# The first expert layer as one program: shared tiles, experts, shared tiles

**Profile.** How to read it: one execution, slowest core, us unless ns; L and a number is a source line. 1 busy time by engine, 2 the same in 40 slices (tenths; PEclk the granted TensorE clock), 3 DMA queues, 4 the chain that set the end, 5 groups by cost and what they waited for, 6 DMA issues and landing times. The chain is left out here.

```text
span 1317.7 us, 32407 instructions
## 1 busy us (share of the span) xinstructions
PE 1165.8 (88%) x9966; PEld 973.3 (74%) x9966; DVE 895.9 (68%) x2007; ACT 826.1 (63%) x2790; POOL 757.7 (58%) x673
## 2 busy tenths in 40 slices
PE   2999999999999759899068999999999999849993
PEld 1777777777777559777047899898989989849893
DVE  3777777777778556322756778787877887754555
ACT  0888888888899533223347676667666666625552
POOL 2788878888887232000646656676767676541036
PEclk9999999999999859899589999999999999969997
DMA  7911211211120214011200000000000000503356
GB/s 230 313 59 56 90 48 48 87 57 48 52 92 2 63 60 166 17 53 55 84 9 5 5 5 17 10 21 4 24 4 20 4 17 3 159 23 107 109 152 193
DMA packets 76175, 84.61 MB, mean 64 GB/s; under 512 B 7126, under 2 KB 71613, under 8 KB 75830
## 3 DMA queue, kind: packets, MB, share of 16 engines
q1 hardware_dynamic: 71478, 70.98, 17.1%
q0 software_dynamic: 4608, 12.52, 3.1%
HBM read 46.06 MB, written 37.49 MB: 63 GB/s over the span
## 5 line engine op out<-in xcount | busy, mean ns | idle before, releaser
L364 POOL TENSOR_TENSOR probs<-probs,rden 128x1024 f32<-128x1024 f32 x128 | 242.4, 1894 | 67.8 <-DVE rden L594 61.4
L527 ACT ACTIVATE probs<-ps_s,neg_max 128x256 f32<-128x256 f32 x512 | 240.3, 512 | 0.5 <-DVE neg_max L575 0.3
L1776 PE MATMUL a_ps_p<-second_parts,a_rowsT_high 128*128 128x512 f32 x512 | 174.1, 421 | 4.0 <-DVE a_sin L2010 2.5
L1714 POOL TENSOR_TENSOR a_cos<-a_cos,a_sin 128x512 f32<-128x512 f32 x96 | 124.7, 1299 | 69.1 <-DVE a_sin L2010 68.3
L575 DVE TENSOR_REDUCE neg_max<-ps_s 128x4 f32<-128x1024 f32 x128 | 155.7, 1216 | 5.4 <-PE ps_s L431 5.4
L1923 ACT ACTIVATE a_probs<-a_ps_s,a_neg_max 128x128 f32<-128x128 f32 x256 | 90.4, 365 | 106.7 <-DVE a_neg_max L2017 106.7
L431 PEld LDWEIGHTS ps_s<-ctx_split,q_split 64*128 64x128 f32 x1536 | 106.6, 191 | 49.0 <-issue 44.8
L462 PE MATMUL ps_o<-o_w,ctx_T 128*64 128x256 f32 x1024 | 138.8, 392 | 0.6 <-ACT heads L542 0.6
L431 PE MATMUL ps_s<-ctx_split,q_split 64*128 64x256 f32 x1536 | 135.5, 307 | 1.8 <-ACT probs L527 1.8
L527 ACT ACTIVATION_READ_ACCUMULATOR probs<-ps_s,neg_max 128x1 f32 x512 | 125.0, 244 | 0.0
L1724 POOL TENSOR_TENSOR a_probs<-a_probs,a_rden 128x512 f32<-128x512 f32 x64 | 66.8, 1044 | 94.5 <-DVE a_rden L2023 94.3
(11 more groups left out here) (329 smaller groups left out, 3133.1 us busy)
## 6 DMA issues: line engine op xcount, KB each, us to landing
picked_rows<-zero SPq DMA_DIRECT2D x16, 1152.0 KB, 5.1
a_rows<-picked_rows SPq DMA_DIRECT2D x46, 128.0 KB, 2.0
picked_rows<-e_y SPq DMA_DIRECT2D x46, 128.0 KB, 1.7
w<-L_ffn_W SPq DMA_DIRECT2D x4, 1408.0 KB, 11.7
ctx_twice<-ctx SPq DMA_DIRECT2D x32, 128.0 KB, 2.8
x_all<-x SPq DMA_DIRECT2D x4, 512.0 KB, 5.4
ctx_tile<-ctx SPq DMA_DIRECT2D x16, 128.0 KB, 2.1
w<-L_ffn_W SPq DMA_DIRECT2D x2, 1024.0 KB, 14.1
```

What stands on the lines that cost most here:

```text
L364: nc.gpsimd.tensor_tensor(p3, p3, rden[:, j % 4, :].unsqueeze(2).to_broadcast([P, 4, D]), ALU.mult).then_inc(probs_ready, 1)
L527: last = nc.scalar.activation(probs[:, j % 4, c, :], ps_s[:, j % 2, c, :], ACT.Exp, bias=neg_max[:, j % 4, c:c + 1], scale=1.0, accum_out= ...
L1714: nc.gpsimd.tensor_tensor(turned_cos[:, n], turned_cos[:, n], turned_sin[:, n], ALU.add).then_inc(summed_up, 1)
L1776: last = nc.tensor.matmul(ps_p[n][:], rowsT[r][:, k, source, c, :], weights[w][:, c, :], start=(m == 0), stop=(m == 5))
```

**Starting point.**

| what | us |
|---|---|
| time, median of 3 (1318.07 to 1322.08) | 1318.87 |
| the profiled execution: own time / span | 1319.49 / 1317.7 |
| busy: PE / DVE / ACT / POOL | 1165.8 / 895.9 / 826.1 / 757.7 |
| logits: first normalisation starts | 452.73 |
| ranking: starts (logits copied) | 472.75 |
| shared expert: first matmul starts | 485.29 |
| experts: first table rows asked for | 550.60 |
| experts: last result copied out of PSUM | 626.78 |
| second attention: first normalisation starts | 663.96 |

**Reference program.**

```python
def _moe(x, Wg, W1, W3, W2, sw1, sw3, sw2):
    ...
    probs = jax.nn.softmax(xt @ Wg, axis=-1)
    eidx = jnp.argmax(probs, axis=-1)
    gate = jnp.take_along_axis(probs, eidx[:, None], 1)[:, 0]
    oh = jax.nn.one_hot(eidx, E, dtype=jnp.int32)
    pos = (jnp.cumsum(oh, axis=0) * oh).sum(-1) - 1
    keep = pos < C
    flat = jnp.where(keep, eidx * C + pos, E * C)
    xd = jnp.zeros((E * C, d), x.dtype).at[flat].set(xt, mode='drop')
    ...
    h = jax.nn.silu(jnp.einsum('ecd,edh->ech', xd, W1)) * jnp.einsum('ecd,edh->ech', xd, W3)
    oe = jnp.einsum('ech,ehd->ecd', h, W2).reshape(E * C, d)
    out = jnp.take(oe, jnp.minimum(flat, E * C - 1), axis=0)
    out = out * (gate * keep.astype(x.dtype))[:, None]
    shared = jax.nn.silu(xt @ sw1) * (xt @ sw3) @ sw2
    return (out + shared).reshape(b, sl, d)
...
x = x + _L0_ffn_ref(_layernorm(x, axis=-1), L0_ffn_Wg, L0_ffn_W1, L0_ffn_W3, L0_ffn_W2, L0_ffn_sw1, L0_ffn_sw3, L0_ffn_sw2)
x = x + _L1_xattn_ref(_layernorm(x, axis=-1), ctx_2048, L1_xattn_wq, ...)
```

**Change tried.** The programs from the logits to the next layer norm become one, `first_experts`. After the logits the engines walk 32 blocks in one pipeline: shared tiles 0 to 6, the 16 expert jobs, shared tiles 7 to 15. Tokens are ranked in two halves of 8 tiles; the second half's counts add the first half's tokens. Gathers start when the last job is stored, into six buffers, and sums and moments (`add_results`, `moments`) stand in VectorE's list at fixed blocks 27 to 33. Projection weights are split in eight pieces between blocks, into memory that used experts' weights leave free. The output weights are split in the first steps of `second_attention`. The next inverse deviation is made by Ln and Exp on ScalarE instead of Sqrt and a reciprocal. The shared expert's weights are loaded during the first attention.

```diff
+LEAD = 7
+BLOCKS = [("tile", t) for t in range(LEAD)] + [("job", n) for n in range(TILES)] + [("tile", t) for t in range(LEAD, TILES)]
+JOB_AT = LEAD
...
+GATHER_AT = [LEAD + 20 + t // 3 for t in range(TILES)]
...
+PIECE_AT = [JOB_AT + n for n in (8, 10, 12, 13, 14, 16, 17, 18)]
+PIECE_DOWN = [0, 0, 0, 0, 6, 8, 12, 14]
...
+                load_queries(sp)
+                load_rope(sp)
+                sp.wait_ge(shared_low, len(shared_pieces))
+                load_keys(sp)
+                sp.wait_ge(scattered, 16 * TILES)
+                for n in range(TILES + 3):
+                    if n < TILES:
+                        if n > 1:
+                            sp.wait_ge(rows_turned, JOB_AT + n - 1)
+                        sp.dma_start(rows[:, n % 2, :], table[n * P:(n + 1) * P, :]).then_inc(rows_ready[n % 2], 16)
+                    if n >= 3:
+                        sp.wait_ge(y_used, JOB_AT + n - 2)
+                        sp.dma_start(results.rearrange("(n p) d -> n p d", p=P)[n - 3], y[:, (n - 3) % 2, :]
+                                     ).then_inc(stored[(n - 3) % 2], 16)
...
+                pool.wait_ge(table_zeroed, 16 * TILES)
+                for t in range(TILES):
+                    if t % HALF_TILES == 0:
+                        pool.wait_ge(slots_ready, t // HALF_TILES + 1)
+                    nc.gpsimd.indirect_dma_start(out=table, out_offset=bass.IndirectOffsetOnAxis(ap=scatter_at[:, t:t + 1], axis=0),
+                                                 in_=xn_all[:, t, :], in_offset=None,
+                                                 bounds_check=SLOTS - 1, oob_is_err=False).then_inc(scattered, 16)
+
+                for k in range(2):
+                    pool.wait_ge(stored[k], 16 * TILES // 2)
+                for t in range(TILES):
+                    wait(pool, added, t - GOT0 + 1)
+                    nc.gpsimd.indirect_dma_start(out=got[:, t % GOT0, :], out_offset=None, in_=results,
+                                                 in_offset=bass.IndirectOffsetOnAxis(ap=gather_at[:, t:t + 1], axis=0),
+                                                 bounds_check=SLOTS - 1, oob_is_err=False).then_inc(gathered[t % GOT0], 16)
+
...
+                pe.wait_ge(gates_loaded, 32)
+                for t in range(TILES + 1):
+                    if t < TILES:
+                        turn_for_logits(t)
+                    if t > 0:
+                        make_logits(t - 1)
+                    if t == 12:
+                        count_tokens(0)
+                for k in range(count + 2):
+                    if k < count:
+                        turn_rows(k)
+                    if 0 <= k - 2:
+                        turn_hidden(k - 2)
+                    if 0 <= k - 1 < count:
+                        hidden(k - 1)
+                    if k == 1:
+                        count_tokens(1)
+                    if 0 <= k - 2:
+                        down(k - 2)
...
+                act.wait_ge(shared_loaded, SHARED_EXPERT_LOADED)
+                for whole, high, _ in shared_pieces:
+                    nc.scalar.copy(high, whole).then_inc(shared_high, 1)
+                for t in range(TILES):
+                    turned_for_logits(t)
+                    if t == 12:
+                        exponents(0)
+                for k in range(count + 2):
+                    if k < count:
+                        keep_rows(k)
+                    if k == 0:
+                        exponents(1)
+                    if 0 <= k - 2:
+                        keep_hidden(k - 2)
+                    if 0 <= k - 1 < count:
+                        silu(k - 1)
+                    if k in PIECE_AT:
+                        keep_high(PIECE_AT.index(k))
+                act.wait_ge(var_done, TILES)
+                nc.scalar.activation(log_variance[:], mean_var[:, :, 1:2], ACT.Ln, bias=eps[:, 0:1], scale=1.0).then_inc(log_done, 1)
+                act.wait_ge(log_done, 1)
+                nc.scalar.activation(rstd[:], log_variance[:].rearrange("p t o -> p (t o)"), ACT.Exp, scale=-0.5)
...
+                def add_results(t):
+                    dve.wait_ge(gathered[t % GOT0], 16 * (t // GOT0 + 1))
+                    if GATHER_AT[t] >= position(t) + 2:
+                        dve.wait_ge(y_used, position(t) + 1)
+                    nc.vector.scalar_tensor_tensor(x_all[:, t, :], got[:, t % GOT0, :], gate[:, t:t + 1], x_all[:, t, :],
+                                                   ALU.mult, ALU.add).then_inc(added, 1)
...
+                for t in range(TILES):
+                    nc.vector.tensor_scalar(xn_all[:, t, :], x_all[:, t, :], mean_var[:, t, 0:1], column(rstd, t),
+                                            ALU.subtract, ALU.mult).then_inc(normed, 1)
...
+                choose(0)
+                place(0)
+                choose(1)
+                ready = [max(GATHER_AT[t], position(t) + 2) for t in range(TILES)]
+                measured = 0
+                for k in range(count + 2):
+                    if k < count and BLOCKS[k][0] == "tile":
+                        part_rows(k)
+                    if 0 <= k - 2 and BLOCKS[k - 2][0] == "tile":
+                        part_hidden(k - 2)
+                    if 0 <= k - 1 < count:
+                        multiply(k - 1)
+                    if 0 <= k - 2:
+                        take_y(k - 2)
+                    if k == 1:
+                        place(1)
+                    if k == JOB_AT + 4:
+                        rope_tables()
+                    if k - 1 in PIECE_AT:
+                        keep_low(PIECE_AT.index(k - 1))
+                    for t in range(TILES):
+                        if GATHER_AT[t] == k:
+                            add_results(t)
+                    for t in range(TILES):
+                        if ready[t] == k:
+                            moments(t)
+                            measured += 1
+                            dve.wait_ge(stats_done, measured)
+                            nc.vector.bn_aggr(mean_var[:, t, :], stats[:, t, :]).then_inc(var_done, 1)
...
+                    for n in range(H1 // 2):
+                        if at_step(i, j, n // 2):
+                            whole, high, _ = output_piece(n)
+                            nc.scalar.copy(high, whole).then_inc(out_high, 1)
...
+                def part_output_weights(n):
+                    whole, high, low = output_piece(n)
+                    dve.wait_ge(out_high, n + 1)
+                    nc.vector.tensor_tensor(low, whole, high, ALU.subtract).then_inc(out_low, 1)
...
+                    for n in range(H1 // 2):
+                        if at_step(i, j, n // 2 + 1):
+                            part_output_weights(n)
+                    if at_step(i, j, 16):
+                        dve.wait_ge(consts, 9)
...
+                    if at_step(i, j, 7):
+                        pe.wait_ge(out_low, H1 // 2)
```

More of the change, by code:

```diff
@@ L663 @@
 SHARED_EXPERT_LOADED = 16 * 7
[L666 to L736, removed]
@@ L752, in __call__, with tiles_upto, position, first_experts @@
         self.eng.wait_ge(self.sem, self.n)
[L755 to L766, removed]
+LEAD = 7
+BLOCKS = [("tile", t) for t in range(LEAD)] + [("job", n) for n in range(TILES)] + [("tile", t) for t in range(LEAD, TILES)]
+JOB_AT = LEAD
+HALF_TILES = TILES // 2
+GOT0 = 6
+def tiles_upto(k):
+    return sum(kind == "tile" for kind, _ in BLOCKS[:k + 1])
+def position(t):
+    return BLOCKS.index(("tile", t))
+GATHER_AT = [LEAD + 20 + t // 3 for t in range(TILES)]
+PIECE_AT = [JOB_AT + n for n in (8, 10, 12, 13, 14, 16, 17, 18)]
+PIECE_DOWN = [0, 0, 0, 0, 6, 8, 12, 14]
+def first_experts(nc, x_all, stats, mean_var, rstd, ident, gate_w, gates_loaded, shared_whole, shared_loaded, w13, w2, loaded,
+                  load_queries, load_keys, load_rope, q_w, kv_w, second_loaded, q_parts, kv_parts, angle, norms, angle_loaded,
+                  tables, mask, table, results, table_zeroed, live):
+    before = len(SPENT)
     with ExitStack() as ctx:
@@ L771, in first_routing @@
         BF = mybir.dt.bfloat16
-        wide = lambda a: a.unsqueeze(2).to_broadcast([P, TILES, E])
+        s13, s2 = shared_whole
+        shared_parts = [(s.sb(f"s13_{part}", [P, 2, 2 * HID0], F32R), s.sb(f"s2_{part}", [P, 3, D], F32R))
+                        for part in ("high", "low")]
+        xn_all = s.sb("xn_all", [P, TILES, D])
+        logit_xT = s.sb("logit_xT", [P, 2, D])
+        logits = s.sb("logits_f", [P, TILES, E])
         from_eight = s.sb("r_from_eight", [P, E])
@@ L785, in first_routing @@
         idx = s.sb("r_idx", [P, 2, TILES])
+        scatter_at = s.sb("scatter_at", [P, TILES], I32)
+        gather_at = s.sb("gather_at", [P, TILES], I32)
         ones = s.sb("r_ones", [P, P], BF)
         upto = s.sb("r_upto", [P, P], BF)
-        ps_c = s.ps("r_ps_c", [P, 512])
+        rows = s.sb("job_rows", [P, 2, D])
+        xT_at = nc.sbuf_base
```

(195 more changed lines are left out.)

552 lines of the change are left out of this document (155 added, 397 removed).

**Effect.** Faster: a run takes 3.1% less time than it did.

The changed kernel takes 1278.91 us (median of 4, 1277.58 to 1279.34) against 1318.84: a ratio of 0.969, 95% interval 0.9678 to 0.9702, so it is faster. The profiled execution has a span of 1276.8 us against 1317.7, so 40.9 us are to be found. Busy times hardly moved (PE 1164.9 us, DVE 889.2, ACT 828.1, POOL 755.1): what went is idle time.

| stretch | before, us | after, us | difference |
|---|---|---|---|
| start to the first normalisation for the logits | 452.73 | 452.44 | -0.29 |
| from there to the first hidden matmul | 34.83 | 23.88 | -10.95 |
| from there to the layer's last result leaving PSUM | 139.22 | 141.06 | +1.84 |
| from there to the second attention's first transpose | 38.87 | 3.96 | -34.91 |
| from there to the third group of transposes | 46.63 | 51.38 | +4.75 |

A forecast was written before the change was run, and what follows sets the result against it. The prediction took the kernel around the change as bound by one chain after another, not by an engine. Gains of 53 us less costs of 13 gave net about 40 us, so 1279 us, range 1267 to 1294.

The forecast's parts named there:

- ranking by halves: Ahead of the shared expert, TensorE waits 6.8 and 4.7 us for the ranking; halves hide about 9 of 11.5 us.
- Main cause: Between the experts' last matmul and the second attention's first, all but about 5 of 38.9 us idle goes: 34 us.
- One pipeline: Shared and expert tiles: one pipeline instead of two saves about 10 us of fill and drain.
- Sums and moments in the blocks: Six blocks: 2.2 to 3 us VectorE work each ahead of its subtraction, costing about 1.2 us a block, 7 us.
- First blocks, scatters, weight splits: Ranking halves in first blocks, scatters the first job awaits, projection-weight splits between blocks: together cost about 3 us.
- Output weights in the attention's opening: Second attention's opening steps: output-weight split, 8 x 0.68 us on VectorE, moves there and costs about 3 us.

**Why the prediction was right, and where its terms were off.**

The sum was 53 us of gain less 13 of cost, 1279 us; measured were 1278.91. The direction and the main mechanism held. The closeness is luck in part: the gains came out about 3 us larger than forecast, by an effect that the prediction did not name (under ranking by halves), and the costs larger by about as much.

**Main cause.** The wait of 38.9 us between the experts' last matmul and the second attention's first became one of 4.0 us. Two moves did it. The gathers, sums and moments run beside nine shared tiles: with all sixteen tiles put ahead of the jobs the wait was 30.4 us and the kernel took 1293.6 us, 14.7 more. And the splits of the projection weights run beside the jobs: put behind the last block they made the wait 11.2 us and the time 1284.1, 5.2 more. Predicted for the whole stretch: 34 us; measured: 34.9. Undone one at a time, the two moves bring back 26.4 and 7.2 us of wait, 33.6 of the 34.9.

**Ranking by halves: a smaller gain than forecast, and another beside it.** Predicted were 9 us; the stretch from the layer's first normalisation to the first hidden matmul fell from 34.83 to 23.88 us, 10.95 less. But ranking under the logits gave only 7.05 of them: with both halves ranked after all logits the stretch took 30.93 us, and the kernel 1284.2, 5.3 more. The other 3.9 us the prediction did not name. In the kernel before, VectorE's one-hot, cast and shift took 2.81, 1.17 and 0.83 us while GpSimd subtracted the shared expert's weights beside them; in the change that subtraction runs under the logits, and the three steps take 0.19 to 0.25 us for half the tokens, 1.3 us for all. That the subtraction beside them caused this is read from the traces; it was not run alone.

**One pipeline.** Predicted 10 us of fill and drain; the step from the last shared tile's result to the first job's fell from 14.68 to 4.26 us, 10.4 less. Fusing has not been undone alone; this term rests on the two traces and is not shown by a run.

**Sums and moments in the blocks: under-sized.** The prediction put 1.2 us a block and 7 us in all on them. Its 2.2 to 3 us of VectorE work a block was right (2.82), but four pitches grew by 1.91 us and one by 1.04, 8.7 us. (The pitch is the time from one block's result to the next.) The prediction priced the delay of one subtraction and left out that VectorE would become the slower engine: its work and TensorE's down matmuls (the last of a block) now follow each other in a ring, in which VectorE's only idle time is 1.00 us of waiting for these matmuls. With the statistics alone left out the pitch was 3.90 us instead of 5.50, and the kernel took 1271.0 us, 7.9 less.

**First blocks, scatters, weight splits: about 3 predicted, about 2 found.** The second half's ranking cost about 1 us (from the first hidden matmul to the first result 9.58 us, 8.57 with both halves ranked ahead and 8.26 in the kernel before), the splits of the projection weights 0.9 in three tiles and nothing in the jobs, and no wait for the scatters shows.

**Output weights in the attention's opening: the other term mis-sized.** The prediction took 8 x 0.68 us from a stage in which GpSimd did other things, and said 3 us. In the opening of the second attention (up to the third group of its transposes) six of VectorE's eight subtractions for the low part of these weights share their time with GpSimd's rotary products: a pair takes 2.4 to 2.75 us beside them and 1.29 while GpSimd is idle, and what TensorE needs waits behind it. The opening got 4.75 us longer. With the subtractions left out it took 46.9 us instead of 51.4 and the kernel 1273.7 us, 5.2 less. The remainder of the program took 604.1 us, 1.3 less than before and 1.0 more than without the subtractions; the cause of that is not shown.

Of the changed kernel's costs, VectorE's statistics between the last tiles and its output-weight subtractions are thus worth 7.9 and 5.2 us by runs, were there a free place for them. About 1 us of either is the last tile, for which TensorE's granted clock was 0.96 to 1.00 in both of those runs' traces and fell to 0.50 in the changed kernel's.

**What to carry to other kernels.**

When a stage is a chain of small steps during which TensorE idles, look for independent matmuls elsewhere (here nine tiles of the shared expert, which need nothing of it) and put them beside the chain; the gain is the chain less what its steps cost the blocks that they now sit in. Price that cost where the steps will stand, and not where they stood: by the order of the engine's list (what has to wait behind them), and by the neighbours that they will meet. Here a weight subtraction cost nothing beside the expert jobs, its full 1.2 us behind the blocks, and one of half that size 1.7 times its old time (1174 ns for 684) beside GpSimd's products.

**What the hardware showed beside this.**

Two table loads stand around the layer's last step, in ScalarE's timeline of the changed kernel:

```profile
614.02 1.28 ACT L1034 ACT_TABLE_LOAD   x1
618.59 0.31 ACT L1034 ACTIVATE next_log_variance<-mean_var,next_eps 128x16 f32<-128x16 f32 x1 [3.29 <-DVE mean_var L1172]
618.92 1.28 ACT L1036 ACT_TABLE_LOAD   x1
620.21 0.21 ACT L1036 ACTIVATE rstd<-next_log_variance 128x16 f32<-128x16 f32 x1
620.68 1.28 ACT L1928 ACT_TABLE_LOAD   x1 [0.26 <-PEq L810]
...
628.23 0.30 ACT L1849 ACTIVATE a_log_sq<-a_mean_sq,rms_eps 128x4 f32<-128x4 f32 x1 [0.76 <-DVE a_mean_sq L1953]
628.56 0.21 ACT L1853 ACTIVATE a_inv_rms<-a_log_sq 128x4 f32<-128x4 f32 x1
```

The load ahead of the logarithm lies in idle time, the one between it and the exponential (1.28 us) on the path, and a third, of the set that the program asks for by its name there (`natural_log_exp_and_others`), opens the next program, where a logarithm and an exponential then follow each other with no load between them. The Trainium skill, ScalarE: Activation LUTs, section Table sets: the hidden batching unit, says that one load serves a logarithm and the exponential after it, as one set holds both. The third load agrees with that; the pair that the change adds does not, and the measurement decides: as the pair was built here, it took two. What a load of that set ahead of both would give was not run.

TensorE's clock fell in the middle of the last tile. The windows of the changed kernel (us; busy us by engine; granted clock; DMA share; GB/s) and the last down matmuls (start us, us):

```profile
606.00:613.00 7.00, 4.83 (x34) 4.53 (x35) 5.04 (x17) 1.00 (x3) 0.00 (x0) 1.00 0.07 19
613.00:616.00 3.00, 1.37 (x8) 1.11 (x7) 1.84 (x6) 1.82 (x3) 0.00 (x0) 0.82 0.00 0
616.00:618.00 2.00, 1.35 (x7) 1.05 (x5) 0.51 (x2) 0.00 (x0) 0.00 (x0) 0.50 0.00 0
```

```profile
612.46 0.28 PE L951 MATMUL first_ps_y<-s_high,first_hT_low 128*128 128x256 f32 x1
...
615.06 0.58 PE L951 MATMUL first_ps_y<-s_high,first_hT_high 128*128 128x256 f32 x1 [1.63 <-DVE first_hT_low L1089]
615.44 0.41 PE L951 MATMUL first_ps_y<-s_low,first_hT_high 128*128 128x256 f32 x1
```

After waits of 1.0 to 1.7 us in each of the five blocks before and of 1.63 here, TensorE ran these nine at the lower of its two levels, 1.2 GHz (granted 0.50 from 616 us on): 410 ns each behind the first, instead of 280. The last pitch was 4.25 us here and 3.30 us in the kernel without the output subtractions, which changes nothing ahead of that tile and had a granted clock of 1.00 from 613 to 616 us and 0.96 to 618. So about 1 us at the end depends on when the clock falls.
